# Sending Q in two halves with a semaphore each, and starting the first score burst on the first half

### Which function is being tuned?

```python
def attn_layer(x, Wqkv, qs, ksc, Wo):
    q, k, v = jnp.split(x @ Wqkv, 3, -1)          # 16 heads of 64
    q = l2norm(q) * qs
    k = l2norm(k) * ksc
    q = q * cos * scale + rotate_half(q) * sin * scale
    k = k * cos * inv + rotate_half(k) * sin * inv
    out = local_attention(q, k, v)                # window 32, looks one window back
    return out @ Wo

for i in range(6):
    x = attn_layer(shift_tokens(x), ...) + x
    x = ffn_layer(shift_tokens(x), ...) + x
```

### Which lines change?

Of the eight Q transfers of a step, the four of quads 0 and 2 are issued first and count on one semaphore, the four of quads 1 and 3 follow and count on another. The first burst waits for the first semaphore, the second burst of the same chunk for the second. POOL, which overwrites Qt in the next step, waits for both.

```diff
-                for hq in range(HQ):
+                for hq in (0, 2, 1, 3):
                     for half in range(2):
                         p0, j0 = hq // 2 * DH + half * W, hq % 2 * HQ
                         e.dma_start(Qb[p0:p0 + W, j0:j0 + HQ, :],
-                                    Qt[hq * W:(hq + 1) * W, half, :, :]).then_inc(s["q_in"], 16)
+                                    Qt[hq * W:(hq + 1) * W, half, :, :]).then_inc(s[("qe_in", "qo_in")[hq % 2]], 16)
...
                 if i == 0:
-                    e.wait_ge(s["q_in"], n * 128 + 128)
+                    e.wait_ge(s["qe_in"], n * 64 + 64)
+                elif i == 1:
+                    e.wait_ge(s["qo_in"], n * 64 + 64)
                 for h in heads:
...
                 if m and p % 2 == 0:
-                    e.wait_ge(s["k_in" if p == 0 else "q_in"], m * 128)
+                    if p == 0:
+                        e.wait_ge(s["k_in"], m * 128)
+                    else:
+                        e.wait_ge(s["qe_in"], m * 64)
+                        e.wait_ge(s["qo_in"], m * 64)
```

More of the change, by code:

```diff
@@ L235, in program @@
             tab_in w_in w1_in veca_in wo_in w2_in vecc_in whv_done whk_done whq_done wlv_done wlk_done wlq_done w1h_done w1l_done xa_done xs_done xh_done xl_done
-            vproj_done vs_done v2_in v2_halo k_in q_in proj_done sq_done mul_done rot_done norm_done rc_done ln_done r_done
+            vproj_done vs_done v2_in v2_halo k_in qe_in qo_in proj_done sq_done mul_done rot_done norm_done rc_done ln_done r_done
             rh_done rl_done rkb_done khat_done k_halo rqt_done rq_done s_done e_done m_done sub_done p_done rs_done
```

### What did one profiled run look like?

The page is one execution under the profiler, slowest core; times in us unless marked ns, Lnnn a source line. Parts: engine busy times, 40 slices in busy tenths (PEclk is TensorE's granted clock), DMA queues, the critical chain, the costliest instruction groups (busy, mean ns, idle before and its releaser), DMA issues. The chain is left out here.

```text
span 1764.5 us, 75677 instructions
## 1 busy us (share of the span) xinstructions
PE 1603.1 (91%) x33590; PEld 1308.3 (74%) x33590; DVE 1226.0 (69%) x1912; ACT 1147.8 (65%) x2115; POOL 1002.6 (57%) x757
## 2 busy tenths in 40 slices
PE   5969899988999999999998999998999999999987
PEld 4557778777777777777787787787777777778765
DVE  7766677675767767767776776776777677677662
ACT  2246677765676776766776677676676676767644
POOL 2155566664656666655675665685566585566551
PEclk9989999998999999999999999999999999999987
DMA  3266665675566567566657656657665665665650
GB/s 129 57 168 136 156 151 131 155 182 132 126 150 155 123 154 204 139 143 154 141 135 184 167 129 152 150 128 184 164 148 133 161 143 137 157 155 123 150 123 25
DMA packets 98567, 252.96 MB, mean 143 GB/s; under 512 B 30016, under 2 KB 36288, under 8 KB 97472
## 3 DMA queue, kind: packets, MB, share of 16 engines
q1 hardware_dynamic: 98240, 248.12, 59.1%
HBM read 44.59 MB, written 2.10 MB: 26 GB/s over the span
## 5 line engine op out<-in xcount | busy, mean ns | idle before, releaser
L803 DVE SCALAR_TENSOR_TENSOR UV<-ps,veca,rope 128x512 f32<-128x512 f32 x768 | 530.7, 744 | 187.5 <-PE ps L381 163.7
L1210 POOL TENSOR_TENSOR KK<-UV 128x512 f32<-128x512 f32 x192 | 241.6, 1280 | 396.3 <-DVE UV L803 393.0
L955 ACT ACTIVATE sq<-ps 128x512 f32<-128x512 f32 (+1 forms) x400 | 228.1, 583 | 269.5 <-PE ps L381 176.8
L1210 POOL TENSOR_TENSOR Qtb<-UV 128x512 f32<-128x512 f32 x192 | 243.1, 1288 | 92.4 <-DVE UV L803 92.4
L381 PE MATMUL ps<-xh,wh 128*128 128x256 f32 x768 | 244.4, 318 | 4.4 <-DVE UV L803 2.5
L381 PEld LDWEIGHTS ps<-PT,V 64*64 64x64 f32 x12288 | 199.1, 137 | 45.0 <-issue 38.6
L1229 POOL TENSOR_TENSOR E<-E,ri 128x1024 f32<-128x1024 f32 x96 | 182.7, 1903 | 78.6 <-DVE ri L876 73.2
L381 PE MATMUL ps<-PT,V 64*64 64x32 f32 x12288 | 215.7, 222 | 8.0 <-issue 5.0
L381 PE MATMUL ps<-xh,wl 128*128 128x256 f32 x768 | 217.1, 283 | 0.9 <-issue 0.9
L381 PE MATMUL ps<-xl,wh 128*128 128x256 f32 x768 | 217.2, 283 | 0.0
L1220 POOL TENSOR_TENSOR E<-E,mx 128x1024 f32<-128x1024 f32 x96 | 182.7, 1903 | 58.6 <-DVE mx L870 58.6
(11 more groups left out here) (128 smaller groups left out, 3113.9 us busy)
## 6 DMA issues: line engine op xcount, KB each, us to landing
V<-Vs SPq DMA_DIRECT2D x672, 128.0 KB
KK<-KK SPq DMA_DIRECT2D x384, 128.0 KB
Qtb<-Qtb SPq DMA_DIRECT2D x384, 128.0 KB, 2.4
rope<-in_c_rope SPq DMA_DIRECT2D x48, 512.0 KB
raw<-in_Wqkv SPq DMA_DIRECT2D x6, 1536.0 KB, 7.8
V<-Vs SPq DMA_DIRECT2D x96, 64.0 KB
V<-V SPq DMA_DIRECT2D x96, 64.0 KB, 2.0
wo<-in_Wo SPq DMA_DIRECT2D x6, 512.0 KB
```

The costliest lines, as they stand in the source:

```text
L803: e.scalar_tensor_tensor(UV[:, p % 2, slot, :].rearrange("p (i t) -> p i t", i=2), ps[:, half, :].rearrange("p (i t) -> p i t", i=2), veca ...
L955: return e.activation(out, in_, f, **kw)
L1210: e.tensor_tensor(dst, u, v, op).then_inc(s["rot_done"], 1)
```

### What were the times without the change?

| what | value |
|---|---|
| time, median of 3 runs (lowest to highest) | 1750.26 us (1747.34 to 1756.39) |
| span of the profiled execution | 1764.5 us |
| PE matmul busy | 1603.1 us (91%) |
| DVE busy | 1226.0 us (69%) |
| ACT busy | 1147.8 us (65%) |
| POOL busy | 1002.6 us (57%) |
| score matmuls (ps<-KK,Qtb), busy | 161.3 us, 12288 matmuls |
| Q transfers | 384, median 2.4 us from issue to landing |
| mean granted clock of TensorE | 0.981 of full speed |

### What happened to the run time?

Run time went down by 0.97%.

Measured over 11 runs each, the changed kernel took 1737.72 us (1729.79 to 1743.88) and the kernel before 1753.36 us (1740.88 to 1758.77). The ratio is 0.9903, with a 95% interval of 0.9881 to 0.9926: faster by 15.6 us, or between 13 and 21 us.

A forecast was written before the change was run, and what follows sets the result against it. The prediction took the matmul engine (PE, busy 91%) as the bound. From 20 us plus a few us of removed waits it kept 80%: 1750 - 18 = 1732 us, range 1716 to 1750 us.

The forecast's parts named there:

- PE waits for Q though it is busy 91% of the span: Score bursts on PE: 40 wait for the Q transfers, 35.4 us at the weight loads, on average 0.89 us.
- the four transfers of the first burst land before PE is through with its masks: Q transfers, step shown: the four even ones, issued first, land about half of 6.19 us earlier, before PE reaches its mask matmuls.
- a step gains the smaller of its wait and one burst, 20 us plus a few us: Score bursts: each step gains its wait or 0.74 us, whichever is smaller; at most 30 us, estimated 40 x 0.5 = 20.
- waits without a name: Steps whose wait the profile puts down to "issue": a few us on top of the 20 us.
- a fifth is given back: Projections behind the bursts wait for rotation products, and Q transfers follow K transfers; 80% of the gain kept, 18 us.
- The way to the other side: Projections' products and key chain pace the loop; two-part wait costs a little at 48 x 2 places: about 1753 us.

### Why was the prediction right?

The prediction was 1732 us, faster, with 0.70 for more than 0.5%. Measured were 1737.72 against 1753.36 us, ratio 0.9903; against the earlier median of 1750.26 us, from which the prediction had subtracted, that reads as 12.5 us where it had said 18.

**The main cause.** The first score burst of a step, 0.74 us of matmuls, now runs while the last of the step's eight Q transfers are under way, instead of after them; the time that a step waits for Q shrinks by at most that burst. With the same transfers, order and semaphores, but the second wait moved ahead of the first burst, the kernel took 1763.72 us instead of 1737.72 us, and nothing of the gain was left. And the gain follows the work that stands ahead of the second wait (each ratio is to the kernel before, run beside it):

| work ahead of the wait for the last Q transfers | expected from the steps before, us | time | ratio (95%) |
|---|---|---|---|
| none, new order, one semaphore | 0 | 1753.69 us | 0.9992 (0.9968 to 1.0015) |
| none, new order, two semaphores and waits | 0 | 1763.72 us | 1.0040 (1.0011 to 1.0068) |
| none, old order, two semaphores and waits | 0 | 1763.79 us | 1.0057 (1.0032 to 1.0082) |
| half of the first burst | 8.8 to 10.3 (0.5 to 0.6%) | 1745.23 us | 0.9941 (0.9917 to 0.9966) |
| the first burst (the change) | 14.4 to 17.1 (0.8 to 1.0%) | 1737.72 us | 0.9903 (0.9881 to 0.9926) |
| the first burst, transfers in the old order | 14.4 to 17.1 (0.8 to 1.0%) | 1737.73 us | 0.9887 (0.9853 to 0.9921) |

The Q delay of a step is the time from the end of its first mask matmuls to the start of DVE's first scaling, less the 1.56 us that it takes when Q is there. The second column is the sum, over the 48 steps of the trace before, of the smaller of the step's delay and the work moved ahead of the wait, 0.37 or 0.74 us. Its larger numbers take the whole Q delay, the smaller only the 29 steps whose first burst started late: in five others the matmuls stood still in the middle of the burst with all Q transfers landed, which no earlier start of a burst removes. The interval of the half does not touch that of no work with one semaphore; it overlaps that of the change by a tenth of a per cent. So a gain with half the work is shown; that it is smaller than the whole gain is likely, and it fits the sum.

**That PE waits for Q though it is busy 91% of the span: right.** A high busy share does not rule such waits out. Before the change the first burst waited for Q in 29 of 48 steps, 24.2 us in all; after it a burst waited in 12 steps, 11.2 us. Of what is left 2.6 us lie in the first step and 2.9 us in the last, and in four steps the last transfer took 3.7 to 4.3 us to land instead of 2.4 us; why is not known.

**That the four transfers of the first burst land before PE is through with its masks: right in all but one step.** The first burst started late in 29 steps before and in one after, the very first of the stack; there it started 2.49 us before the last of the eight transfers landed. In the step at 808 us of the changed kernel's trace it started 0.08 us before the modelled end of the masks. What had not been foreseen is that the new order was not needed for it: with the old order, where the last transfer that the first burst needs is the sixth, the kernel took 1737.73 us. A transfer is issued every 0.63 us (median), and in the steps that show it the sixth landed 1.24 to 1.34 us ahead of the eighth, two issues, although each took 2.4 us from issue to landing (median). The transfers in flight overlap, they land as far apart as they were issued, and a burst of 0.74 us fits between the sixth and the eighth.

**That a step gains the smaller of its wait and one burst, 20 us plus a few us: the rule right, the term too large.** It was taken as 40 waits of 0.5 us plus some from waits without a name. The 40 were places where the weight loads waited. Weight loads run ahead of the matmuls (in the step at 831 us of the trace before they waited for 1.23 us and the matmuls for 0.93 us), and the matmuls of the first burst waited in 29 steps only, many for less than 0.5 us. Step by step the same rule gives 14.4 us, or 17.1 us with every delay of the scaling counted. The change removed 13.0 us of waiting for Q between the two traces and 15.6 us of time.

**That a fifth is given back: not seen.** The projections behind the bursts were to hold PE up, since their products come when they come. In the changed kernel the second burst of the step at 808 us ends at 809.85 us, and the products on DVE are ready at 809.61 us, so in this step they did not hold PE up. With 14.4 to 17.1 us to gain by the rule and 15.6 us measured (13 to 21 us), the time follows the removed wait about one for one; the interval leaves room for a small share given back. The two errors, 20 us and more instead of 14.4 to 17.1 us and a share of 80% instead of about all, offset each other. That 18 us were forecast and 15.6 us came is in part luck.

**The way to the other side: its second half has something in it.** It was a loop paced by the projections and the keys, plus a small cost of the wait in two parts. The first is refuted by the gain. The second holds for two waits in a row: with both ahead of the first burst the kernel was 0.4% slower with the new order (1763.72 us) and 0.6% with the old one (1763.79 us, ratio 1.0057, 1.0032 to 1.0082), while the new order on one semaphore cost nothing (1753.69 us). The Trainium skill, Perfetto Trace Analysis, Identifying Dependency Chains, says that an instruction which waits on several engines may get extra semaphore instructions put ahead of it. The traces agree, for two waits on transfers: both slower kernels have 48 semaphore instructions more on the matmul engine than the others (364 against 316), each of 51 ns, and the first burst starts 0.14 us behind the last landing instead of 0.04 us. That explains 0.09 us in each of the 28 and 32 steps in which the burst waited, some 3 us of the 7 to 10 us lost. The rest was not located. The mean granted clock was 0.980 in the runs of both and 0.982 in those of the kernel before beside them, which may be part of it or its result. The changed kernel does not pay this: its trace has 316 such instructions like the kernel before, and its bursts start 0.04 us behind the landing. POOL waits for two semaphores in all three, but its semaphore instructions are 100 in every trace, and the changed kernel is fast with them.

**Why the spans differ by 34.8 us and the times by 15.6 us.** Each span is that of a single execution, and the kernel before took between 1740.88 and 1768.54 us in its runs. A step usually takes 32.8 to 34.5 us. In the trace before, the first step took 41.3 us and step 9, at the start of a layer, 41.8 us; after, they took 35.4 and 34.3 us, together 13.4 us less. In step 9 the stretches of both show what happened. Before (window, length, busy time and instructions of PE, weight loads, DVE, ACT, POOL, then the granted clock, DMA share, GB/s):

```profile
395.00:400.00 5.00, 1.66 (x43) 1.42 (x46) 3.32 (x6) 1.75 (x4) 3.14 (x3) 0.97 0.95 204
400.00:410.00 10.00, 8.82 (x130) 7.95 (x125) 4.22 (x5) 4.88 (x8) 5.08 (x4) 0.50 0.10 23
410.00:418.00 8.00, 7.59 (x182) 6.52 (x180) 3.99 (x8) 4.55 (x8) 3.42 (x3) 1.00 0.60 134
```

After:

```profile
376.00:400.00 24.00, 21.84 (x480) 18.65 (x468) 20.49 (x30) 14.86 (x28) 18.48 (x15) 1.00 0.79 219
400.00:410.00 10.00, 9.50 (x217) 7.16 (x211) 3.49 (x8) 9.12 (x17) 2.78 (x2) 1.00 0.75 164
```

Before, PE stood idle for most of 5 us, 3.16 us of it in one piece behind the first of eight transposes, and then its granted clock was 0.50 for 10 us, the lower of its two levels, 1.2 GHz. The trace after has no such stretch there. What ended the idle time is not in the profile:

```profile
398.09 0.98 PE L566 MATMUL ps<-ident,E 128*128 128x128 f32 x7 [3.16 <-issue]
```

This stall does not come or go with the change: with the split wait and the old order, which is as fast as the change, the same place has it too (3.20 us idle, 42.0 us for step 9), and with both waits first step 9 took 39.7 us. So the 19 us by which the spans differ more are for the most part a matter of which execution was traced.

### What carries over to other kernels?

When a consumer waits for a group of transfers and its first part needs only some of them, give those a semaphore of their own. An estimate of the gain is the sum, over the steps, of the smaller of the step's wait and the work that can be put ahead of the last wait: take it step by step from the trace and from the matmuls' own waits, since here 40 weight-load waits times a mean gave 20 us where the steps gave 14.4 us. Put work between the two waits: two in a row cost 0.4% and 0.6% here. Reordering the transfers gained nothing here, where the early group landed 1.24 us or more ahead of the last in the old order too and the burst took 0.74 us; a longer burst or an earlier need may differ, which was not tried.

### What did the runs show of the hardware that was not expected?

Two waits in a row ahead of one burst on the matmul engine, where one had stood, made the kernel 0.4% and 0.6% slower in two kernels (ratios 1.0040 and 1.0057, both intervals above 1), 7 to 10 us over 48 steps. Each pair brought one more semaphore instruction of 51 ns on that engine, and the burst started 0.14 us behind the last landing instead of 0.04 us, which is some 3 us in all. The same two waits with a burst between them brought no such instruction, and each burst started 0.04 us behind its landing.

Eight transfers of 128 KB, issued every 0.63 us and 2.4 us each from issue to landing (medians), landed as far apart as they were issued: the sixth 1.24 to 1.34 us ahead of the eighth.

A stretch of some 3 us in which the matmul engine had no work at a layer's start was followed by 10 us at the lower level of the granted clock (0.50 from 400 to 410 us in the trace before), and the step took 41.8 us instead of about 34. It came in some executions and not in others of nearly the same program.
